# Stages moved ahead of the masking product, one halving in the search loop, the pool's stages reordered, one root for two norms

**Profile.** How to read it: one execution, slowest core, us unless ns; L and a number is a source line. 1 busy time by engine, 2 the same in 40 slices (tenths; PEclk the granted TensorE clock), 3 DMA queues, 4 the chain that set the end, 5 groups by cost and what they waited for, 6 DMA issues and landing times. The chain is left out here.

```text
span 2452.2 us, 35038 instructions
## 1 busy us (share of the span) xinstructions
PE 2030.8 (83%) x10274; PEld 1612.2 (66%) x10274; DVE 1568.8 (64%) x5458; ACT 1260.6 (51%) x1807; POOL 914.0 (37%) x2935
## 2 busy tenths in 40 slices
PE   5799994999999999679998888888888715328997
PEld 4677773777777778457676666767676514318997
DVE  4655658665655552177778787878787788743443
ACT  4333331333333331798888888887888722003432
POOL 0000000000000000355777777777777735142443
PEclk9899996999999999889999999999999758658999
DMA  4334432434444422211211111111211000217986
GB/s 126 86 83 91 100 84 50 96 85 86 100 85 99 100 76 77 70 59 45 70 51 58 60 58 60 60 59 61 74 44 48 16 7 16 97 37 188 218 209 148
DMA packets 121916, 198.61 MB, mean 81 GB/s; under 512 B 8704, under 2 KB 98624, under 8 KB 121408
## 3 DMA queue, kind: packets, MB, share of 16 engines
q1 hardware_dynamic: 110672, 181.20, 27.0%
q0 software_dynamic: 10992, 14.66, 3.8%
HBM read 144.67 MB, written 51.16 MB: 80 GB/s over the span
## 5 line engine op out<-in xcount | busy, mean ns | idle before, releaser
L801 ACT ACTIVATE AT<-bank 128x512 f32<-128x512 f32 (+1 forms) x364 | 197.5, 571 | 322.6 <-PE bank L646 322.0
L658 PE MATMUL bank<-Xa,AT 128*128 128x256 f32 x1352 | 328.6, 386 | 28.6 <-ACT AT L801 28.6
L690 PE MATMUL bank<-far 128*128 128x257 f32 x1352 | 349.5, 391 | 0.0
L690 PE MATMUL bank<-X,far 128*128 128x257 f32 x1352 | 349.0, 387 | 0.0
L792 ACT COPY L<-bank 128x512 f32<-128x512 f32 (+1 forms) x416 | 191.0, 516 | 302.3 <-PE bank L742 299.8
L658 PE MATMUL bank<-X,AT 128*128 128x256 f32 x1352 | 324.7, 381 | 0.0
L454 POOL MEMSET st<- 128x1 f32 x52 | 5.1, 98 | 855.7 <-ACT E L823 852.1
L690 PEld LDWEIGHTS bank<-far 128*128 128x128 f32 x1352 | 249.5, 192 | 93.2 <-issue 59.6
L690 PEld LDWEIGHTS bank<-X,far 128*128 128x128 f32 x1352 | 246.3, 189 | 90.2 <-issue 56.9
L658 PEld LDWEIGHTS bank<-Xa,AT 128*128 128x128 f32 x1352 | 249.5, 193 | 64.6 <-ACT AT L801 35.8
L646 PE MATMUL bank<-ident,E 128*128 128x128 f32 x1040 | 161.0, 283 | 143.8 <-DVE E L1119 112.4
(11 more groups left out here) (362 smaller groups left out, 4027.5 us busy)
## 6 DMA issues: line engine op xcount, KB each, us to landing
far<-in_adjT SPq DMA_DIRECT2D x104, 832.0 KB, 4.7
M<-in_W1e SPq DMA_DIRECT2D x59, 512.0 KB, 4.3
xg<-stat SPq DMA_DIRECT2D x24, 1170.0 KB, 12.4
E<-xg SPq DMA_DIRECT2D x59, 130.0 KB, 2.7
far<-in_W2e SPq DMA_DIRECT2D x1, 4096.0 KB, 13.1
far<-in_x SPq DMA_DIRECT2D x1, 3328.0 KB, 12.5
h_dram<-hb SPq DMA_DIRECT2D x26, 128.0 KB, 4.7
X<-in_x SPq DMA_DIRECT2D x26, 128.0 KB, 3.1
```

Source lines behind the costliest of these rows:

```text
L658: last = pe.matmul(psA[:, 0:D], AT[:, n % NAT, y, :], (Xa1[:, jt, :] if s else X0[:, jt, 0:D]), start=(jt == 0), stop=(jt == T - 1))
L690: last = pe.matmul(psR[n % 2][:, 0:D + 1], adj[:, j // HALF, j % HALF, :], (X0 if n < T else Xf1)[:, j, :], start=(j == 0), stop=(j == T - 1))
L801: act.activation(AT[:, n % NAT, 0:w, :], psT[n % 2][:, 0:w * P].rearrange("p (y n) -> p y n", y=w), ACT.Relu).then_inc(t_ev, 1)
```

**Timings so far.**

| What | Value |
|---|---|
| time, median of 3 runs | 2453.14 us (2449.53 to 2454.08) |
| the profiled execution: its time, its span | 2453.95 us, 2452.2 us |
| busy share of the span: PE, DVE, ACT, POOL | 83%, 64%, 51%, 37% |
| busy in 1180 to 1870 us (step 1, 690 us): PE, DVE, ACT, POOL | 604.68, 539.04, 567.90, 536.48 us |
| TensorE's idle time ahead of its transposes behind the three tiles that enter the loop | 36.19, 54.73, 55.11 us |
| the last block, 2100 to 2452 us: PE, DVE, POOL busy | 260.02, 162.98, 130.44 us |

**Task.**

```python
def _top_p_attention(X, W1, W2, W3):
    logits = (X @ W1.T @ W2.T) @ (X @ W3.T).T
    probs = softmax(logits)
    # keep, in each row, the largest entries until their sum reaches 0.9
    A = probs * mask
    return A / A.sum(-1, keepdims=True)

def _L0_gnn_ref(X, S, ...):
    R = (S + eye) / (S + eye).sum(-1, keepdims=True)
    for n in range(2):
        A = _top_p_attention(Xa, W1, W2, W3)
        Xf = R @ Xf
        Xa = A @ Xa
        Z = Z + Xf @ U1[n].T + Xa @ U2[n].T
    return layernorm(X + Z) * ln_g + ln_b

x = x + _L0_gnn_ref(_layernorm(x), adj, ...)
# a second layernorm of x, and inside the ffn a third one of that result;
# then a router picks two of eight experts for each row (256 -> 512 -> 256)
x = x + _L0_ffn_ref(_layernorm(x), ...)
```

**Change tried.**

- VectorE in step 1: `slots`, `best_two`, `normal`, `residual` and `moments` stand ahead of `search` and `keep`; `rows_a` stays behind them.
- The loop in `search` halves the bracket once in each round, where it did so three times.
- POOL in a round: `scatter`, `second_scale`, `first_scale`, `shifted`, where it was `shifted`, `first_scale`, `second_scale`, `scatter`.
- `second_scale` takes the two layer norms that follow one another with one reciprocal root, of var*(1 + EPS) + EPS*EPS, where it took two; the addition of EPS takes the place of the copy.
- In the expert block the first three weight loads are issued each with its block's rows, where they were issued ahead of all rows.

```diff
--- before.py
+++ after.py
@@ -541,8 +541,7 @@
 
                 def rsqrt(dst, x, y, a):
 
-                    pool.memset(rq[:, 7:8], -0.5)
-                    link(pool.tensor_scalar(x, x, EPS, None, ALU.add))
+                    link(pool.memset(rq[:, 7:8], -0.5))
                     link(pool.tensor_tensor(y, x, rq[:, 7:8], ALU.pow))
                     link(pool.tensor_tensor(a, y, y, ALU.mult))
                     link(pool.tensor_scalar(a, a, x, -0.5, ALU.mult, ALU.mult))
@@ -553,7 +552,7 @@
                     p = i % 2
                     fresh()
                     pool.wait_ge(s1_ok, i + 1)
-                    link(pool.tensor_copy(rq[:, 0:1], mvA[:, p, 1:2]))
+                    link(pool.tensor_scalar(rq[:, 0:1], mvA[:, p, 1:2], EPS, None, ALU.add))
                     rsqrt(rA[:, p:p + 1], rq[:, 0:1], rq[:, 1:2], rq[:, 2:3]).then_inc(r1_ok, 1)
 
                 def second_scale(i):
@@ -561,12 +560,8 @@
                     p = i % 2
                     fresh()
                     pool.wait_ge(s2_ok, i + 1)
-                    link(pool.tensor_copy(rq[:, 0:1], mvB[:, p, 1:2]))
-                    link(rsqrt(rq[:, 3:4], rq[:, 0:1], rq[:, 1:2], rq[:, 2:3]))
-                    link(pool.tensor_tensor(rq[:, 4:5], rq[:, 3:4], rq[:, 3:4], ALU.mult))
-                    link(pool.tensor_tensor(rq[:, 4:5], rq[:, 4:5], mvB[:, p, 1:2], ALU.mult))
-                    link(rsqrt(rq[:, 5:6], rq[:, 4:5], rq[:, 1:2], rq[:, 2:3]))
-                    pool.tensor_tensor(rB[:, p:p + 1], rq[:, 5:6], rq[:, 3:4], ALU.mult).then_inc(r2_ok, 1)
+                    link(pool.tensor_scalar(rq[:, 0:1], mvB[:, p, 1:2], 1.0 + EPS, EPS * EPS, ALU.mult, ALU.add))
+                    rsqrt(rB[:, p:p + 1], rq[:, 0:1], rq[:, 1:2], rq[:, 2:3]).then_inc(r2_ok, 1)
 
                 def shifted(i):
 
@@ -621,13 +616,13 @@
                         halve(k + 3, 1)
                     if k == T:
                         block_constants()
-                    if there(k - 1):
-                        shifted(k - 1)
-                        first_scale(k - 1)
+                    if there(k - 5):
+                        scatter(k - 5)
                     if there(k - 2):
                         second_scale(k - 2)
-                    if there(k - 5):
-                        scatter(k - 5)
+                    if there(k - 1):
+                        first_scale(k - 1)
+                        shifted(k - 1)
                 for h in range(NXS):
                     pool.wait_ge(sc[h], 32 * len(range(h, T, NXS)))
 
@@ -1055,13 +1050,12 @@
                             dve.wait_ge(m_ok, i + 1)
                         link(dve.tensor_scalar(TT, total, TOP_P, None, ALU.mult))
                         digest(p, W, TT, Fh)
-                        for _ in range(HALVINGS):
-                            link(dve.tensor_scalar(c(6), hi[:, 0:1].bitcast(I32), 0.5, None, ALU.mult))
-                            link(dve.scalar_tensor_tensor(t[:, 0:1].bitcast(I32), lo[:, 0:1].bitcast(I32), 0.5,
-                                                          c(6), ALU.mult, ALU.add))
-                            link(dve.scalar_tensor_tensor(M[:, :], e, t[:, 0:1], e,
-                                                          ALU.is_ge, ALU.mult, accum_out=t[:, 1:2]))
-                            bracket(p, TT)
+                        link(dve.tensor_scalar(c(6), hi[:, 0:1].bitcast(I32), 0.5, None, ALU.mult))
+                        link(dve.scalar_tensor_tensor(t[:, 0:1].bitcast(I32), lo[:, 0:1].bitcast(I32), 0.5,
+                                                      c(6), ALU.mult, ALU.add))
+                        link(dve.scalar_tensor_tensor(M[:, :], e, t[:, 0:1], e,
+                                                      ALU.is_ge, ALU.mult, accum_out=t[:, 1:2]))
+                        bracket(p, TT)
 
                         link(dve.scalar_tensor_tensor(c(6), hi[:, 0:1], -AIM, TT, ALU.mult, ALU.add))
                         dve.tensor_tensor(c(7), lo[:, 1:2], hi[:, 1:2], ALU.subtract)
@@ -1293,12 +1287,6 @@
                                 select(1, k + 1)
                             if there(k - 1):
                                 sums(1, k - 1)
-                            if there(k + 1):
-                                search(1, k + 1)
-                                keep(1, k + 1)
-                        if there(k):
-                            rows_a(s, k)
-                        if s == 1:
                             if there(k - 5):
                                 slots(k - 5)
                             if there(k - 4):
@@ -1309,6 +1297,11 @@
                                 residual(k - 2)
                             if there(k - 1):
                                 moments(k - 1)
+                            if there(k + 1):
+                                search(1, k + 1)
+                                keep(1, k + 1)
+                        if there(k):
+                            rows_a(s, k)
                 block_tables()
 
         def carve(src, *shapes):
@@ -1343,9 +1336,9 @@
                     sp.dma_start(W1u[:, b % WBUF, :, :],
                                  a["W1e"][bass.ds(e, 1), :, :, :].rearrange("a p k h -> p (a k) h")).then_inc(w_up[b % WBUF], 16)
 
-                for b in range(WBUF):
-                    weights(b)
                 for b in range(NBLK):
+                    if b < WBUF:
+                        weights(b)
                     r0 = sp.value_load(row_i[0:1, b:b + 1], min_val=0, max_val=E8 * PITCH + (SPARE - 1) * P)
                     if b >= XBUF:
                         sp.wait_ge(x_tp, b - XBUF + 1)
```

**Predicted.** The prediction took step 1's rounds to be bound by a ring through ACT and POOL, with no engine full. 2453 - 56 (rounds) - 22 (loop) - 5 (expert loads, drain) = 2370 us, 8 in 10 between 2320 and 2425 us.

**After the run.** Faster: a run takes 3.2% less time than it did.

The changed kernel takes 2372.74 us (median of 4 runs, 2371.96 to 2374.26), beside 2451.34 us of the kernel before on the same chip: a ratio of 0.968, with a 95% interval of 0.9663 to 0.9697. Its profiled execution has a span of 2370.9 us, 81.3 us less than the one of before.

A forecast was written before the change was run, and what follows sets the result against it.

The forecast's parts named there:

- a ring of ACT's probes and POOL's later stages: Step 1's steady rounds: no engine full, each 39.82 us round a ring, 18.9 us of it ACT and 20.9 us POOL.
- 2.8 us net a round, over 20 rounds: Step 1's full rounds: net gain after VectorE's new waits for TensorE, 56 us over some 20 rounds.
- the 3.3 us taken from POOL: POOL's part of step 1's ring: one root saves 2.7 us and a small step, two copies about 0.5 us.
- the next limit among VectorE's waits for TensorE: Step 1: VectorE, behind the masking product, would meet waits for TensorE's rank and router products, leaving 2.8 us net a round.
- VectorE's moved stages "are needed too": Step 1: 6 us of stages fill VectorE's 7.14 us mask wait; otherwise VectorE, 32.7 us work plus 7.1 us waiting, limits next.
- discounted 29 us to 22 us: Loop in three tiles: two fewer halvings each save 29 us; a second round costs about 26 us more; 22 us on average.
- a term of "a few us": Expert loads and the drain together: a few us, entered in the sum as 5 us.
- The strongest way to a slower kernel that was named: VectorE's new TensorE waits eat the round's gain and all three tiles need second loop rounds: about 2531 us; slower 0.05.

**Why the time came out near the forecast, with two terms far off.**

The kernel went from 2451.34 to 2372.74 us. The prediction said 2370 us from three terms: 56 us in the steady rounds of step 1, 22 us from the loop that halves the bracket once, and 5 us for everything else, the drain and the expert loads. That the time fits is luck: the steady rounds lost 25.4 us, the two stretches with loops in them 31.3 us, and the drain and the experts 24.7 us, so that one overcount and two undercounts cancelled.

**The main cause: one root for two norms.** Put into the kernel before as its only change, with the two copies saved, it took the time from 2453.18 to 2409.03 us, 44.2 us of the 79. The prediction's mechanism for it was right: a steady round was a ring of ACT's probes and POOL's later stages, and POOL's next threshold stood behind those stages. With the root undone alone in the changed kernel, POOL stopped waiting ahead of that threshold, the steady rounds grew by 15.8 us and the kernel by 28.3 us; POOL's new order then keeps part of the gain, for with that order undone too the kernel took another 15.5 us.

**The term that was mis-sized: 2.8 us net a round, over 20 rounds.** The steady stretch lost 25.4 us, not 56. A settled round went from 39.82 to 38.19 us, so of the 3.3 us taken from POOL (3.2 us, by its part of the round in the kernel with the root alone) only 1.6 us shortened it. The prediction looked for the next limit among VectorE's waits for TensorE. It is neither VectorE nor POOL's later stages: every kernel with one root has 790 us in the steady stretch, with either order of VectorE and of POOL, though POOL waits 0.9 to 2.4 us in each settled round. By the waits, the next limit is ACT with TensorE: POOL's next threshold waits 2.19 us for ACT's exponentials, which stand behind ACT's wait of 3.38 us for TensorE's turned rows; no run shortened that wait to try it. The count was high too: only from the seventh round on do rounds of the kernel before take some 39.8 us, 15 in all, and the six before them took 217.6 us there and 218.3 us in the changed kernel.

**A step that failed: VectorE's moved stages "are needed too".** They are not. With the five stages put back behind the masking product, and all else as changed, the steady stretch stayed at 790.66 us (790.50 us with them moved) and the kernel took 2362.94 us, 9.8 us less. The wait of 7.14 us that they fill was slack. The prediction's own figures said so: VectorE's 32.7 us of work fit into a round of 39.8 less 3.3 us. The move loses where VectorE is the path, in the last four tiles: there the stages delay the product, and behind the product VectorE idles 5.28 us for the rank products, a wait that the stages used to fill.

**The loop: right, and larger than counted.** One halving was enough in each of the three tiles that enter the loop; all three loops ran one round. Putting three halvings back cost 31.9 us, where the prediction discounted 29 us to 22 us for second rounds that did not come. About 3 us of it lies outside the three loops: in the three kernels with three halvings the first masking product starts at 78.2 to 78.9 us, in the five with one at 74.4 to 76.0 us, and its tile does not enter the loop.

**The drain: a term of "a few us" that is 20.3 us.** The prediction passed over what bounds the rounds behind the last masking product. There the stages themselves are the path, and the row buffers came free only when POOL's scatter, issued behind both scales, had landed; three such waits were 4.65, 8.29 and 5.49 us. With POOL's old order back alone two such waits return (5.00 and 2.19 us), the drain is 6.3 us longer and the kernel takes 2380.75 us; with the two roots back alone no such wait returns and the drain is 7.1 us longer; with both it is 16.7 us longer, more than the two apart.

The strongest way to a slower kernel that was named, VectorE's new waits together with second loop rounds, came true in its first half only: the new waits exist, cost nothing in the steady rounds, and with the moved stages cost 9.8 us outside of them.

**What to carry to other kernels.**

In a pipeline whose round is a ring through several engines, the idle time that shows on one engine may be slack: before filling it, ask who waits for that engine. An order that makes no difference in the steady rounds can cost in the last ones, where another engine is the path (9.8 us here), and a term removed from the ring is worth only what the next ring leaves (here 1.6 of 3.3 us). Reckon the drain by itself: there the stages are the path, and undoing the shorter chain and the earlier transfer together cost 16.7 us in it, beside the 25.4 us that all changes gave in 21 steady rounds.

**What the runs showed of the hardware.**

A small operation of POOL stands still while VectorE runs an elementwise instruction with two large inputs from SBUF (two tiles, or one tile read as both). In the kernel before, L549, an operation on 128x1 elements, took 3.50 us at 1582.49 us, where its next instance took 0.26 us; VectorE's product over 128x3328 elements (L949) ran from 1582.17 to 1585.86 us.

```profile
1582.49 3.50 POOL L549 TENSOR_SCALAR X<-X 128x1 f32<-128x1 f32 x1
...
1587.96 0.26 POOL L549 TENSOR_SCALAR X<-X 128x1 f32<-128x1 f32 x1
```

In the changed kernel a narrowing step (L491) took 3.58 us under the masking product and mostly 0.19 to 0.20 us elsewhere, and the issue of a round's second scatter took 3.19 us under a product, where it took 0.96 us in the kernel before. POOL:

```profile
1577.66 0.20 POOL L490 TENSOR_TENSOR dG<-tG,loG 128x2 f32<-128x2 f32 x1
1577.81 3.58 POOL L491 TENSOR_TENSOR dG<-tG,hiG 128x2 f32<-128x2 f32 x1
```

It holds throughout: between 1040 and 2130 us all 49 steps of POOL over 2 us in the kernel before, and all 46 in the changed one, overlap such an instruction of VectorE. During VectorE's maximum over one large tile (L944 of the kernel before, 1578.20 to 1581.81 us) POOL's steps kept to their usual times, 0.2 to 0.3 us for most. The Trainium skill, in GPSIMD Engine Reference, section Specifications, states that GpSimd shares its SBUF interfaces with VectorE and meets contention with VectorE instructions that have two SBUF inputs; the trace agrees, with 3.5 us against 0.2 to 0.3 us.

What the stall costs depends on the step that it hits. With the two roots put back alone, it hit in one round the step that hands ACT its next threshold, and that round took 42.60 us where its neighbours took 38.7 us. It may also be why POOL's order counts while POOL holds the round: issued first, the second scatter meets the stall and loses 2.2 us (3.19 for 0.97 us), while in the old order a step of a scale loses 3.2 us (3.50 for 0.26 us in the kernel before). That difference of 1.0 us is near the one between the settled rounds with two roots, 39.6 us in the old order and 38.7 us in the new; no run took the stall away by itself.

A second observation is the gap ahead of the first masking product, behind a loop that the tile does not enter: VectorE idled 4.11 us there in the kernel before, 3.63 us with three halvings put back into the changed kernel and 2.12 us with the root alone in the kernel before, with no releaser in the profile, and not at all in the five kernels whose loop is two halvings shorter. What fills that gap is not shown.
